# A Mamba scan stage with its last Fourier transform on paired frequencies, and a Delta layer whose block-diagonal operands, resets and end of the layer norm are made by GpSimd

**Profile.** One profiled execution on the slowest core, in us unless ns is written; L12 is line 12 of the kernel. 1 busy time (PEld: TensorE's weight loads), 2 busy tenths in 40 slices (PEclk: granted clock), 3 DMA queues, 4 the chain that ended last, 5 costly groups with the idle time before them and its releaser, 6 DMA issues. The chain is left out here.

```text
span 2699.8 us, 26905 instructions
## 1 busy us (share of the span) xinstructions
PE 2129.0 (79%) x8777; PEld 1277.6 (47%) x8777; DVE 1889.8 (70%) x1938; ACT 1256.6 (47%) x2186; POOL 907.8 (34%) x549
## 2 busy tenths in 40 slices
PE   3703869989898998989899893049888898888987
PEld 2302724334343433434343341027776777777776
DVE  5610147988889798797988984866567575675755
ACT  1101455556556555655646541434454444444442
POOL 0053025766666665666756563000000000000000
PEclk7856979999898998989999897559889898898987
DMA  7002332324333333333323231510000000000000
GB/s 265 0 22 64 109 118 103 129 90 142 119 109 121 124 105 111 127 111 116 118 102 139 100 121 38 159 47 13 5 17 19 0 19 8 12 19 0 16 13 4
DMA packets 110228, 206.17 MB, mean 76 GB/s; under 512 B 10488, under 2 KB 87475, under 8 KB 93152
## 3 DMA queue, kind: packets, MB, share of 16 engines
q1 hardware_dynamic: 104288, 195.90, 20.6%
q0 software_dynamic: 5888, 9.61, 1.9%
HBM read 181.72 MB, written 27.26 MB: 77 GB/s over the span
## 5 line engine op out<-in xcount | busy, mean ns | idle before, releaser
L400 POOL TENSOR_TENSOR m_h<-m_h,m_crow 128x1024 f32<-128x1024 f32 x256 | 596.3, 2351 | 431.0 <-DVE m_h L707 251.8
L714 DVE TENSOR_TENSOR_SCAN m_h<-m_dA,m_h 128x1024 f32<-128x1024 f32 x256 | 571.8, 2275 | 162.6 <-ACT m_dA L498 159.4
L644 PE MATMUL m_psY<-m_h,mc_ident 128*128 128x512 f32 x768 | 364.5, 612 | 34.3 <-DVE m_h L720 29.9
L498 ACT ACTIVATE m_dA<-m_delta,m_negA 128x510 f32<-128x510 f32 x512 | 325.1, 678 | 107.4 <-DVE m_h L714 106.6
L707 DVE TENSOR_TENSOR m_h<-m_brow,m_dx 128x2048 f32<-128x2048 f32 x128 | 336.6, 2630 | 5.4 <-PE m_psY L644 5.0
L613 PE MATMUL m_psF<-m_G,mc_wf 128*128 128x512 f32 x640 | 300.6, 617 | 16.1 <-ACT m_Z L509 16.1
L1457 PE MATMUL a_bank<-a_XT,a_M 128*128 128x128 f32 (+1 forms) x1536 | 212.3, 287 | 67.5 <-DVE a_XT L1793 67.5
L644 PEld LDWEIGHTS m_psY<-m_h,mc_ident 128*128 128x128 f32 x768 | 147.7, 194 | 226.7 <-issue 181.1
L1457 PEld LDWEIGHTS a_bank<-a_XT,a_M 128*128 128x128 f32 (+1 forms) x1536 | 191.7, 199 | 89.9 <-DVE a_XT L1793 71.4
L613 PEld LDWEIGHTS m_psF<-m_G,mc_wf 128*128 128x128 f32 x640 | 122.4, 196 | 192.8 <-issue 163.4
L1639 ACT ACTIVATE a_QT<-a_bank 128x256 f32<-128x256 f32 x192 | 74.3, 387 | 260.0 <-PE a_bank L1457 258.6
(11 more groups left out here) (315 smaller groups left out, 3287.6 us busy)
## 6 DMA issues: line engine op xcount, KB each, us to landing
m_brow<-bc_scratch SPq DMA_DIRECT2D x64, 1024.0 KB, 4.9
m_crow<-bc_scratch SPq DMA_DIRECT2D x64, 1024.0 KB, 4.7
cr_convw<-in_convw SPq DMA_DIRECT2D x1, 5120.0 KB, 22.9
e_w<-in_w SPq DMA_DIRECT2D x16, 256.0 KB, 2.9
slots_scratch<-r_zeros SPq DMA_DIRECT2D x1, 2560.0 KB, 9.3
e_xs<-slots_scratch SPq DMA_DIRECT2D x8, 320.0 KB, 4.7
rows_scratch<-e_ys POOLq DMA_DIRECT2D x8, 320.0 KB, 4.6
xrows<-in_x SPq DMA_DIRECT2D x4, 512.0 KB, 5.1
```

The source lines that it names most:

```text
L400: pool.tensor_tensor(hs, hs, crow[:, g % 2, 2 * k:2 * k + 2, :], ALU.mult).then_inc(hc_done, 1)
L498: ins = act.activation(dA[:, e % 2, n, :, 1:], dr, ACT.Exp, scale=negA[:, r, k:k + 1])
L644: mm = pe.matmul(psY[:, c, :], lhsT=ident[:], rhs=turned(h[:, un % NB, n, :]), start=False, stop=un >= 14 and n == last - 1)
L714: dve.tensor_tensor_scan(hq, dA[:, k].rearrange("p n s l -> p (n s l)"), hq, 0.0, ALU.mult, ALU.add).then_inc(scan_done, 1)
```

**Old kernel.**

- median of 3 runs: 2703.06 us (2699.68 to 2703.22)
- profiled execution, its own time: 2701.67 us
- its span in the profile: 2699.8 us
- TensorE matmul busy: 2129.0 us (79%)
- TensorE weight load busy: 1277.6 us (47%)
- VectorE busy: 1889.8 us (70%)
- ScalarE busy: 1256.6 us (47%)
- GpSimd busy: 907.8 us (34%)
- mean granted TensorE clock: 0.878 of full speed

**Computes.**

```python
# layer 0: bidirectional Mamba with a Fourier branch
xf = jnp.fft.fftn(x, axes=(-2, -1))
xc = jnp.concatenate([xf.real, xf.imag], axis=1)
xc = lax.conv_general_dilated(xc, fft_conv_w, (1,), [(2, 2)], ...)      # 512 -> 512 channels, 5 taps
re, im = jnp.split(jax.nn.silu(xc + fft_conv_b[None, :, None]), 2, axis=1)
x_out = jnp.fft.ifftn(lax.complex(re, im), axes=(-2, -1))
z_out = jnp.max(jax.nn.silu(z), axis=-1, keepdims=True)
v = jnp.abs(x_out * z_out)                                              # then a layer norm over l
y = out + out_b[:, :, ::-1] + out_f                                     # two selective scans and v
...
# layer 1: delta rule, 4 heads of 32, causal convolutions and silu ahead of it
def step(S, inp):
    q_t, k_t, v_t, b_t = inp
    kS = jnp.einsum('bhk,bhkv->bhv', k_t, S)
    delta = (v_t - kS) * b_t[..., None]
    S = S + jnp.einsum('bhk,bhkv->bhkv', k_t, delta)
    return (S, jnp.einsum('bhk,bhkv->bhv', q_t, S))
...
o = o * lax.rsqrt(jnp.mean(o * o, axis=-1, keepdims=True) + EPS) * g_rms
y = (o @ Wo) + x                                                        # then a layer norm, ln_g, ln_b
# beside it: a feed-forward branch whose operands are rounded to FP4 in blocks of 16
```

**Change tried.** In the scan stage VectorE folds the frequencies of `Z` into sums and differences of pairs k and 256 - k (`fold`, at unit 8, into a new tile `ZF`). The S3 transforms read `ZF`; the S4 transforms multiply 256 columns where they multiplied 512, with even and odd tables, each half of the bank from two products. `FFT_STEPS` spreads the steps otherwise.
In the Delta layer GpSimd makes the block-diagonal operand as one product with a mask (broadcast over heads and tokens), multiplies v by beta, resets `X` and `XT`, and does the last three passes of the layer norm; these leave ScalarE and VectorE. The pieces of `tail`, `feed` and `head` stand in other slots, and the last part of a chunk (`close`: output, state) comes behind the other pieces of its slot.

```diff
-    FFT_STEPS = [2, 2, 6, 7, 7, 6, 7, 7, 4, 4, 4, 4, 4, 4, 4, 4]
+    FFT_STEPS = [4, 3, 7, 7, 7, 6, 6, 4, 0, 4, 4, 4, 4, 6, 6, 4]
...
+        PARTS1, PARTS0, MAXZ, FOLD = 5, 14, 9, 8
...
+                                if j == S3:
+                                    pe.wait_ge(folded, i + 1)
+                            if j < S4:
+                                mm = pe.matmul(psF[:], lhsT=lhsT, rhs=rhs, start=n == 0, stop=n == len(mms) - 1)
+                            else:
+                                mm = pe.matmul(psF[:, n // 2 * 256:n // 2 * 256 + 256], lhsT=lhsT, rhs=rhs, start=n % 2 == 0, stop=n % 2 == 1)
...
-                        yield from stage(S3 + k, [(Z[:, m, s, kc * P:(kc + 1) * P], dft_s[:, m // 2, m % 2, :]) for m in range(4)])
+                        yield from stage(S3 + k, [(ZF[:, m, s, kc * P:(kc + 1) * P], dft_s[:, m // 2, m % 2, :]) for m in range(4)])
                     for k in range(4):
                         s, dc = k // 2, k % 2
-                        yield from stage(S4 + k, [(U[:, kc, s, a * 256 + dc * P:a * 256 + (dc + 1) * P], dft_s[:, a, kc, :])
-                                                  for a in range(2) for kc in range(2)])
+                        part = lambda kc, a: U[:, kc, s, a * 256 + dc * P:a * 256 + (dc + 1) * P]
+                        even = dft_s[:, 0, 0, 0:256]
+                        yield from stage(S4 + k, [(part(0, 0), even), (part(1, 1), odd_s[:, 1, :]), (part(0, 1), even), (part(1, 0), odd_s[:, 0, :])])
...
+                def fold(i):
+
+                    dve.wait_ge(fft_evicted, i * FJOBS + S3)
+                    low, high = Z[:, :, :, 1:128], Z[:, :, :, 129:256][:, :, :, ::-1]
+                    dve.tensor_tensor(ZF[:, :, :, 1:128], low, high, ALU.add)
+                    dve.tensor_tensor(ZF[:, :, :, 129:256], low, high, ALU.subtract)
+                    dve.tensor_copy(ZF[:, :, :, 0:1], Z[:, :, :, 0:1])
+                    dve.tensor_copy(ZF[:, 0:2, :, 128:129], Z[:, 2:4, :, 128:129])
+                    dve.tensor_scalar(ZF[:, 2:4, :, 128:129], Z[:, 0:2, :, 128:129], -1.0, None, ALU.mult).then_inc(folded, 1)
+
                 def turn(i, has_last, has_next):
                     for s in range(UNITS):
                         scan(i, s, 0)
                         scan(i, s, 1)
+                        if s == FOLD:
+                            fold(i)
...
-    AT = dict(dve_sq=0, act_rms=1, dve_on=1, pe_oT=2, act_oT=2, pe_y=3, dve_res=3, act_std=4, dve_ln=5, pe_xqT=4,
-              act_xqT=4, pe_gu=5, act_gu=5, dve_gu=5, pe_hT=12, act_hT=13, pe_down=13, dve_down=14, pe_proj=7, act_proj=7,
-              act_silu=10, pe_tok=11, act_tok=12, dve_nsq=12, act_norm=13, dve_norm=13, pe_fm=14, act_fm=14, act_bd=1)
-    CONV = (7, 8, 9)
-
-    XQ, HQ = {0: 3, 1: 3, 2: 6, 3: 2}, {6: 1, 7: 4, 8: 2, 9: 1, 10: 3, 11: 2, 13: 1}
+    AT = dict(dve_sq=0, act_rms=1, dve_on=1, pe_oT=2, act_oT=2, pe_y=3, dve_res=4, act_std=5, dve_ln=6,
+              pe_xqT=4, act_xqT=4, pe_gu=6, act_gu=6, dve_gu=6, pe_hT=14, act_hT=14, pe_down=15, dve_down=15,
+              pe_proj=1, act_proj=1, act_silu=8, pe_tok=9, act_tok=9, dve_nsq=10, act_norm=11, dve_norm=11, pe_fm=13, act_fm=13)
+    CONV = (2, 5, 6)
+
+    XQ, HQ = {0: 1, 1: 4, 2: 3, 3: 6}, {7: 1, 8: 2, 9: 3, 10: 1, 11: 2, 12: 2, 13: 3}
...
+                def release(i, ck):
+                    for s in range(2):
+                        wait("d_ready", at(i, ck, s) + 1)
+                        reset(s)
+
+                def reset(s):
+                    step()
+                    pool.tensor_copy(X[:, s], over_h(ident[:]))
+                    pool.tensor_copy(XT[:, s], over_h(ident[:])).then_inc(s_["x_reset"], 1)
+
+                def heads(i):
+                    wait("tok_out", 4 * i + 4)
+                    wait("beta_out", 2 * i + 1)
+                    hv = tok[:, :, 2, :].rearrange("p n (h d) -> p n h d", d=AD)
+                    pool.tensor_tensor(hv, hv, beta[:, 0].unsqueeze(3).broadcast_to([P, G, AH, AD]), ALU.mult)
+                    own = masks[:, 1, 0::AD].unsqueeze(1).unsqueeze(3).broadcast_to([P, 3, AH, P])
+                    for ck in range(2):
+                        for s in range(2):
+                            wait("fm_out", 4 * i + 2 * s + ck + 1)
+                            rows = fm[:, 2 * s + ck, 0:3].unsqueeze(2).broadcast_to([P, 3, AH, P])
+                            ins = pool.tensor_tensor(bd[:, ck, s], rows, own, ALU.mult)
+                        ins.then_inc(s_["bd_out"], 1)
+
+                def norm(i):
+                    wait("ln_ready", i + 1)
+                    v = xres[:]
+                    step(pool.tensor_tensor(v, v, over_n(lng_s[:]), ALU.mult))
+                    step(pool.tensor_tensor(v, v, over_n(lnb_s[:]), ALU.add))
+                    pool.tensor_tensor(acc[:], acc[:], v, ALU.add).then_inc(s_["res_added"], 1)
+
+                def turn(i, has_last, has_next):
+                    if has_last:
+                        norm(i - 1)
+                    release(i, 0)
+                    if has_next:
+                        heads(i + 1)
+                    release(i, 1)
+                    clear()
+
+                wait("consts_loaded", 16 * consts.LOADS)
+                for s in range(2):
+                    reset(s)
+                heads(0)
+                clear()
+                turn(0, False, True)
+                with pool.Fori(1, NPAIR - 1) as i:
+                    turn(i, True, True)
+                turn(NPAIR - 1, True, False)
+                norm(NPAIR - 1)
...
-                            wait("proj_out", i * 3 + 6) if not last else wait("hT_out", i * 4)
+                            wait("h_out", i * G + G)
...
+                def close(i, slot):
+                    ck, k = divmod(slot, NL + 2)
+                    if k == NL + 1:
...
-                        for s in range(2):
-                            reset(s)
...
-                        heads(i, 0)
-
-                def heads(i, ck):
-
-                    wait("fm_out", 4 * i + 4)
-                    for s in range(2):
-                        for hd in range(AH):
-                            rows = slice(hd * AD, (hd + 1) * AD)
-                            ins = copy(bd[rows, ck, s, :, hd, :], fm[rows, 2 * s + ck, :, :])
-                    ins.then_inc(s_["bd_out"], 1)
...
-                        link(dve.tensor_tensor(v, v, bcast(st[:, 3, :], DM), ALU.mult))
-                        link(dve.tensor_tensor(v, v, over_n(lng_s[:]), ALU.mult))
-                        link(dve.tensor_tensor(v, v, over_n(lnb_s[:]), ALU.add))
-                        dve.tensor_tensor(acc[:], acc[:], v, ALU.add).then_inc(s_["res_added"], 1)
+                        dve.tensor_tensor(v, v, bcast(st[:, 3, :], DM), ALU.mult).then_inc(s_["ln_ready"], 1)
...
-                            dve.tensor_tensor(hd(3), hd(1), bcast(beta[:, 1, n, :], AD), ALU.mult)
-                            ins = dve.tensor_tensor(hd(2), hd(2), bcast(beta[:, 0, n, :], AD), ALU.mult)
+                            ins = dve.tensor_tensor(hd(3), hd(1), bcast(beta[:, 1, n, :], AD), ALU.mult)
...
+    odd = np.where(k[:P, None] == 0, (-1.0) ** k[None, :], s[:P])
```

More of the change, by code:

```diff
@@ L154 @@
 class MambaConstants:
-    LOADS = 7
+    LOADS = 8
     FOLD_LOADS = 3
@@ L208, in mamba_fft @@
         winT_s, dft_s, wf_s, wk, xp_s, dtT_s, wout_s = consts.winT, consts.dft, consts.wf, consts.wk, consts.xp, consts.dtT, consts.wout
-        small_s, ident = consts.small, consts.ident
+        small_s, ident, odd_s = consts.small, consts.ident, consts.odd
         negA = sb("negA", [P, 2, 32])
@@ L1446, in _, with wait, step @@
                 pool.memset(pad[:, :, :, 0:3], 0.0)
-                pool.memset(QT[:], 0.0)
-                pool.memset(bd[:], 0.0).then_inc(s_["pads_zeroed"], 1)
+                pool.memset(QT[:], 0.0).then_inc(s_["pads_zeroed"], 1)
+                done = [1]
+                def wait(name, n):
+                    pool.wait_ge(s_[name], n)
+                def step(ins=None):
+                    done[0] += 1
+                    if ins is None:
+                        pool.sem_inc(s_["pool_step"], 1)
+                    else:
+                        ins.then_inc(s_["pool_step"], 1)
+                    pool.wait_ge(s_["pool_step"], done[0])
@@ new lines, in clear @@
+                def clear():
+                    step()
+                    pool.sem_clear(s_["pool_step"])
+                    done[0] = 0
+                def release(i, ck):
[3 more added lines that the diff above has]
+                def reset(s):
+                    step()
+                    pool.tensor_copy(X[:, s], over_h(ident[:]))
+                    pool.tensor_copy(XT[:, s], over_h(ident[:])).then_inc(s_["x_reset"], 1)
@@ L1535, in tail @@
                         wait("oT_out", i + 1)
+                        if has_next:
+                            wait("beta_out", 2 * i + 5)
```

(16 more changed lines are left out.)

59 lines of the change are left out of this document (29 added, 30 removed).

**After the run.** The edit saved 3.3% of the run time.

The change made the kernel faster: 2612.16 us median of four runs (2607.48 to 2615.59) against 2701.37 us (2696.02 to 2703.22) before, ratio 0.9672 with a 95% interval of 0.9648 to 0.9696. That is 89 us less. The profiled execution took 2607.48 us, its span is 2605.8 us.

A forecast was written before the change was run, and what follows sets the result against it. No single engine's throughput was taken as the bound: VectorE losing time to TensorE and ScalarE in the scan stage, small hand-overs in the Delta layer. Gains near 50 us and 40 us gave 2614 us, between 2565 and 2670.

The forecast's parts named there:

- two terms: Whole kernel: the scan stage gains 6 us a turn, near 50 us; the Delta layer 5 us a turn, 40 us.
- The scan stage: Last transform at 256 columns saves 7.3 us a turn, folding costs about 3, fewer steps in units 6 to 8: 6 gained.
- The seam of two Delta turns: Without ScalarE's block copies, TensorE's 2.77 us wait for D goes; the 12 products behind lose about 3 us of 8.23.
- GpSimd's costs: Delta layer: some 27 us of GpSimd work a turn, 2.35 us per 1024 elements; resets near 5 us, giving 1 to 2 back.
- The way to the other side: Delta layer: late GpSimd products and resets stall TensorE twice a turn, costing 8 us; 2725 us, chance of slower 0.07.

**Why the prediction was right in its total and wrong in its two terms.**

I forecast 2614 us (2565 to 2670) and the kernel took 2612.2 us. The total is right because two errors cancelled: I gave the scan stage 50 us and the Delta layer 40 us, and they gave 14.5 and 73.6 us by the medians, 9.0 and 85.0 us by the spans of the profiled executions. That the sum came out is luck.

**The main cause.** Of the 89 us, 73.6 us come from the Delta layer, whose turns went from 111.2 to 99.2 us. A kernel with the new slots and the later close of a chunk, but with the block copies, resets and norm passes still on ScalarE and VectorE, has turns of 103.5 us and takes 2633.7 us, where the new scan stage with the old Delta layer takes 2685.7 us: the arrangement is worth 52.0 us. GpSimd's part on top of it is worth 21.5 us (to 2612.2 us); in the old slots its turns are 107.3 us. In turn lengths the two shares add up nearly, 7.7 and 3.9 us of 12 us. In the time of the whole kernel they don't: the old slots with GpSimd's part took 2658.7 us (four runs, 2650.7 to 2675.8), 41.6 us less than before.

**What the arrangement does** is to keep TensorE supplied. In two turns its idle time fell from 28.4 to 17.8 us, and its busy time for the same records from 193.6 to 181.2 us, because the granted clock rose from 0.90 to 0.97. Before, the clock fell most behind two starved stretches in each turn, at the seam of two turns (0.74 in the 11 us from 2247.7 us on) and in slots 8 and 9 (TensorE waited 4.8 us, then 0.74 in the next 11 us). Within such a window it changes between 1.2 and 2.4 GHz: of the 12 products of 512 columns at the seam, which took 8.23 us before and 5.42 us after, the weight loads start 0.85 us apart at first and 0.43 us apart later (kernel before):

```profile
2250.50 0.34 PEld L1457 LDWEIGHTS a_bank<-a_bd,a_fm 128*128 128x128 f32 x1 [0.52 <-issue]
2251.35 0.34 PEld L1457 LDWEIGHTS a_bank<-a_bd,a_fm 128*128 128x128 f32 x1 [0.52 <-issue]
...
2254.13 0.19 PEld L1457 LDWEIGHTS a_bank<-a_bd,a_fm 128*128 128x128 f32 x1 [0.24 <-issue]
2254.56 0.19 PEld L1457 LDWEIGHTS a_bank<-a_bd,a_fm 128*128 128x128 f32 x1 [0.24 <-issue]
```

The Trainium skill, TensorE: Matmul & The Clock Gate, section "What's actually happening", says that a gate passes half or all of the clock pulses, by how busy the engine has been lately; the two distances agree with half and all. Waiting isn't the whole account of the clock here: in the 11.1 us from 2181.1 us on it was 0.85 although TensorE was busy in all of them.

```profile
2181.10:2192.20 11.10, 11.10 (x57) 7.91 (x56) 9.64 (x14) 6.69 (x14) 0.00 (x0) 0.85 0.05 13
```

**The scan stage, mis-sized by a factor of three.** The step said that 7.3 us of TensorE work a turn less, 3 us of VectorE work more and fewer steps in units 6 to 8 make 6 us a turn. TensorE's work fell nearly as forecast, by 46.9 us in seven turns (the rows of the last transform alone went from 116.4 to 78.5 us in all eight), but the turns shrank by 12 us in all. Neither half of the step was worth its amount of work. With the folding left out, so that TensorE's relief and the new `FFT_STEPS` act alone, seven turns are 23.5 us shorter than before: 3.4 us a turn, half of the 7.3. The folding, sized rightly as work (1.22, 1.21 us and three of 0.17 us), then takes 1.7 us a turn back, 14.5 us of the whole kernel. VectorE was the nearer limit: it is busy for 976 of 1096 us after, 89%, and its work grew by 29.4 us. Of these the folding is 20.6 us; 13.4 us, on which I had not counted, are the sums of `delta` and `dx`, which now run beside products of GpSimd and take 2.23 us on average instead of 1.20. I treated VectorE's 20 us of idle time a turn as something that TensorE would give back; of 139 us of waiting for decays in seven turns 94 us went, but 52 us came back as other waits for the same ScalarE and TensorE. How much of the gain belongs to the shorter transform and how much to the new `FFT_STEPS` was not tried.

**The seam of two Delta turns, right.** The step was that without ScalarE's eight block copies TensorE saves 2.8 us of waiting and about 3 us in the products behind. The wait is gone and the products went from 8.23 to 5.42 us, 2.8 us less. But this isn't GpSimd's doing alone. With GpSimd's part in the old slots the wait for D is gone and the products take 7.10 us; with ScalarE's copies kept in the new slots they take 5.42 us too, since the feed-forward products, 2.92 us, now stand between D and its use.

**The middle of the turn, missed.** I read only the seam. In slots 8 and 9 two rounding passes and a convolution, 6.2 us from 2197.5 us on, stood ahead of the growth of `XT` for which TensorE waited 4.8 us. Leaving out three passes of 1.64 us there made the turn of the kernel before 6.1 us shorter; leaving out three equal ones in slot 10 made it 1.8 us shorter. The new slots spread these passes and move the convolutions to slots 2, 5 and 6; TensorE's waits for `XT` in two turns fell from 17.6 to 5.8 us. What this move alone gives was not tried, as all pieces moved at once.

The new slots also lost something that I did not foresee. The projections no longer stand ahead of the second chunk's first products; TensorE waits there 3.58 us for VectorE to write the state, and the products take 7.63 us where they took 5.40. With ScalarE and VectorE doing GpSimd's part in the same slots the wait is 2.69 us and the products take 7.09 us, so 1.4 us of these 5.8 us a turn come with GpSimd. The rest I put down to the moved projections by reading the traces; no run put them back.

**GpSimd's costs, too high.** I took 2.35 us per 1024 elements for all of its work, 27 us a turn, with resets of about 5 us that would give 1 to 2 us back. It has 24.0 us a turn (47.9 in two), a product of 1536 elements with two broadcast inputs takes 2.77 us undisturbed (1.8 ns an element against 2.3), and four resets take 2.4 us (0.61 us each), 3.7 us beside VectorE. What I expected of the resets, 1 to 2 us to get back, did not come up: in two turns of the kernel after VectorE waits for none of them. The passes that left VectorE gave it no relief, as others got longer beside GpSimd: in two turns it was busy for 151.2 us, against 147.8 us with them kept in the same slots. The way to the other side, TensorE waiting for GpSimd at a chunk's start, did not come about even with the old slots, where the operands had one slot less: there the turn still got 3.9 us shorter.

**What to carry to other kernels.**

In a chain of small hand-overs ask of each stretch what stands in front of the operation that the busiest engine waits for, not how much work an engine has: 4.9 us of VectorE were worth 6.1 us in one slot and 1.8 us in another. A gap of TensorE is paid twice, once as waiting and once by the slower clock behind it, so read the granted clock in windows of a tenth of a turn and look at every low one. After pieces have moved, look for the gap that they left: here 5.8 us a turn were lost at the second chunk's start, from which the projections had moved away. Where two engines are both nearly full (TensorE 91% and VectorE 85% here), work taken from one and given in part to the other moves the time by far less than the difference: 47 us less on TensorE and 29 us more on VectorE made 12 us.

**What the runs showed of the hardware that I had not expected.**

VectorE and GpSimd shut each other out. The last pass of the rounding, 128 x 1408 elements, takes 1.63 us in every turn of the kernel before and 4.08 us after, where it meets GpSimd's block products (timeline, kernel after):

```profile
2183.52 4.08 DVE L1971 TENSOR_TENSOR a_a<-a_lo,a_scale 128x1408 f32<-128x1408 f32 x1
```
```profile
2182.56 3.56 POOL L1505 TENSOR_TENSOR a_bd<-a_fm,lc_masks 128x1536 f32<-128x1536 f32 x1 [20.89 <-ACT a_fm L1734]
...
2186.09 4.16 POOL L1505 TENSOR_TENSOR a_bd<-a_fm,lc_masks 128x1536 f32<-128x1536 f32 x1
```

It starts 1.0 us into the first of the four products and ends at 2187.6, 1.5 us after that product has ended (2186.1), which is the time of the pass alone. The second product then ends at 2190.25, 2.65 us after the pass, about the 2.77 us that one takes undisturbed. So they run one behind the other. With ScalarE making the blocks in the same slots the pass takes 1.63 us. The 32 block products took between 2.77 and 4.16 us, 3.05 us in the median. In the scan stage VectorE's sum of `delta` and `dx` (1.20 us before) took up to 3.64 us where it began beside a product of GpSimd, while the scans, with one input in PSUM, kept 2.27 us beside 2.35 us products. The Trainium skill, SBUF — State Buffer, section "SBUF: two separate sides", says that VectorE operations with two SBUF inputs and GpSimd operations that read SBUF take a shared pair of ports for a whole instruction and that the later one waits; the trace agrees, with the 4.08 us.

What it costs: TensorE waits 1.2 us a turn for the late pass of the rounding. In the middle of the turn three convolution passes take 3.67 us beside GpSimd's norm and resets, against 2.33 us without GpSimd, and TensorE's wait for the state behind them is 3.58 us against 2.69. In the scan stage it is the 13.4 us of longer sums on the engine nearest to its limit; what these are worth in time was not measured.
